# Folding the attention head weights in the search rounds of an earlier stage

### What does this kernel compute?

```python
# stage C
sim = jnp.einsum('bhnd,bhmd->bnm', Q, K) / (jnp.sqrt(jnp.float32(d)) * H)
k = max(1, int(n * TOP_K_RATIO))            # 153 of 512
topk_vals = jax.lax.top_k(sim, k)[0]
...
# stage E, 16 heads
q_hk = (hidden_q @ Wq.T).reshape(b, s, H, K)
q_big = jnp.einsum('bshk,hkq->bshq', q_hk, w_kc_q)
...
q_r = jnp.einsum('bshq,hqr->bhsr', q_big, W_qr)
k_r = jnp.einsum('bld,hdr->bhlr', kv_rope, W_kr)
scores = jnp.einsum('bhsr,bhlr->bhsl', q_r, k_r)
attn = jax.nn.softmax(scores, axis=-1)
ctx_c = jnp.einsum('bhsl,bld->bhsd', attn, kv_rope)
ctx_lat = jnp.einsum('bhsd,hkd->bshk', ctx_c, w_kc_kv)
out = ctx_lat.reshape(b, s, H * K) @ Wo.T
```

### What was edited?

The loop that folds the weights is taken out of stage E on all four engines that ran it. Its matmuls follow the similarity matmuls of stage C on TensorE. ScalarE's copies and VectorE's subtractions are put between the counts of the search, one head in three half rounds, from the third half round on; the 16 updates of X by VectorE move to one in three half rounds as well. The raw weights and the folded `w_qkw` lie where the operands of the similarity lay, and `w_g`, `w_u` and `w_wkr` get space of their own in stage C. The search loop of ScalarE, which was a loop on the chip, is written out. In stage E the first two loads of folded weights no longer wait for the zeros that GpSimd writes.

```diff
@@ buffers of stage C
+        w_g = m("w_g", [P, 2, 2, 2 * D], F32R)
+        w_u = m("w_u", [P, 2, E_R])
+        w_wkr = m("w_wkr", [P, 2, P])
+        m = mem("C1")
+        c_ctxT = m("c_ctxT", [P, B * S])
...
+        stack["C1"].close()
+
+        m = mem("C1")
+        w_blob = m("w_blob", [P, 2, 2, E_RAW])
+        w_qkw = m("w_qkw", [P, 2, 2, E_QKW], F32R)
+        stack["C1"].close()
@@ SyncE, stage C
+                sp.wait_ge(sem("c_sim_ps"), TILES)
+                c_blob_load(0)
+                c_blob_load(1)
+                for n in range(E_PAIRS):
+                    c_pair_store(n)
+                    if n + 2 < E_PAIRS:
+                        c_blob_load(n + 2)
@@ SyncE, stage E (the loop of e_blob_load and e_pair_store is taken out)
-                sp.wait_ge(sem("zeros"), 1)
+                for v in range(2):
+                    sp.wait_ge(sem(f"e_pair_kept{v}"), 32 * (E_PAIRS // 2))
                 for d in range(2):
                     e_qkw_load(d)
+                sp.wait_ge(sem("zeros"), 1)
@@ ScalarE, stage C
-                search_scalar(act, B, ROUNDS * B, c_sim, c_junk, c_tk[:, 3, :], c_tk[:, 4, :], TB)
+                def c_u_scalar(n):
+                    act.wait_ge(sem("e_u_ps"), n + 1)
+                    act.activation(w_u[:, n % 2, :], ps[:, 0, 0:E_R], ACT.Copy).then_inc(sem("e_u"), 1)
...
+                def c_qkw_scalar(n):
+                    d, u = divmod(n, 2)
+                    act.wait_ge(sem("e_mg_ps"), n + 1)
+                    if d >= 2 and u == 0:
+                        act.wait_ge(sem(f"e_pair_kept{d % 2}"), 32 * (d // 2))
+                    act.activation(w_qkw[:, d % 2, 0, 0:C * P].rearrange("p (c n) -> p c n", c=C)[:, :, u * E_R:(u + 1) * E_R],
+                                   ps[:, 1, 0:C * E_R].rearrange("p (c n) -> p c n", c=C), ACT.Copy).then_inc(sem("e_mg_hi"), 1)
+
+                def c_g_scalar(n):
+                    d, u = divmod(n, 2)
+                    act.activation(w_g[:, d % 2, 0, u * D:(u + 1) * D], ps[:, 2, :], ACT.Copy).then_inc(sem("e_mg_hi"), 1)
+
+                for h in range(2 * ROUNDS):
+                    c_count_scalar(h // 2, 2 + h % 2)
+                    n, part = divmod(h - W_FIRST, 3)
+                    if 0 <= n < E_HEADS:
+                        if part == 0:
+                            c_u_scalar(n)
+                        if part == 1:
+                            c_qkw_scalar(n)
+                            if n % 2:
+                                c_wkr_scalar(n // 2)
+                        if part == 2:
+                            c_g_scalar(n)
@@ VectorE, stage C
+                for h in range(2 * ROUNDS):
+                    n, part = divmod(h - W_FIRST, 3)
+                    for t in range(TB):
+                        c_count_vector(h, t)
+                        if t == 1:
+                            if part == 0 and 0 < n <= E_HEADS:
+                                c_g_vector(n - 1)
+                                if n % 2 == 0:
+                                    c_wkr_vector(n // 2 - 1)
+                            if part == 1 and 0 <= n < TILES:
+                                c_fold_vector(n)
+                            if part == 2 and 0 <= n < E_HEADS:
+                                c_qkw_vector(n)
@@ TensorE, stage C
+                for n in range(E_HEADS):
+                    d, u = divmod(n, 2)
+                    if u == 0:
+                        pe.wait_ge(sem(f"e_blob_in{d % 2}"), 32 * (d // 2 + 1))
+                    raw = w_blob[:, d % 2, u, :]
+                    kcq, wqr, wq, wkv, wo = (raw[:, a:b] for a, b in zip(E_CUTS, E_CUTS[1:]))
+                    for c in range(3):
+                        t = pe.matmul(ps[:, 0, 0:E_R], kcq[:, c * P:(c + 1) * P], wqr[:, c * E_R:(c + 1) * E_R], start=c == 0, stop=c == 2)
+                    t.then_inc(sem("e_u_ps"), 1)
+                    if n:
+                        pe.wait_ge(sem("e_mg"), 2 * n)
+                    pe.matmul(ps[:, 2, :], wkv, wo, start=True, stop=True)
+                    pe.wait_ge(sem("e_u"), n + 1)
+                    for c in range(C):
+                        t = pe.matmul(ps[:, 1, c * E_R:(c + 1) * E_R], wq[:, c * P:(c + 1) * P], w_u[:, n % 2, :], start=True, stop=True)
+                    t.then_inc(sem("e_mg_ps"), 1)
+                pe.wait_ge(sem("e_mg"), 2 * E_HEADS)
```

More of the change, by code:

```diff
@@ L156, in search_tries @@
             return n * (ROUNDS + 1) + r + 1
[L158 to L164, removed]
         def search_pool(pool, k, n, counted, low, even, odd, cand, cnt, take, w, kth, size):
@@ L246, in program @@
         m = mem("C")
[L247 to L251, removed]
         c_sim = m("c_sim", [P, TILES, S])
@@ L259, in program @@
         c_junk = [c_junks[:, j, :] for j in range(TILES)]
+        w_g = m("w_g", [P, 2, 2, 2 * D], F32R)
[3 more added lines that the diff above has]
+        c_ctxT = m("c_ctxT", [P, B * S])
+        c_ctx_hi, c_ctx_lo = m("c_ctx_hi", [P, B * S], F32R), m("c_ctx_lo", [P, B * S], F32R)
+        c_w = m("c_w", [P, 2, DC])
+        c_w_hi, c_w_lo = m("c_w_hi", [P, 2, DC], F32R), m("c_w_lo", [P, 2, DC], F32R)
+        c_qk_hi, c_qk_lo = m("c_qk_hi", [P, 2, 2, S], F32R), m("c_qk_lo", [P, 2, 2, S], F32R)
+        stack["C1"].close()
[3 more added lines that the diff above has]
+        stack["C1"].close()
         stack["C"].close()
@@ L269, in program @@
         m = mem("E")
-        e_blob = m("e_blob", [P, 2, E_RAW])
-        stack["E"].close()
-        m = mem("E")
         e_xs = m("e_xs", [P, 2, 2, 2, S], F32R)
-        e_wkr = m("e_wkr", [P, 2, P])
-        e_u = m("e_u", [P, 2, E_R])
         e_qkw = m("e_qkw", [P, 2, 2, E_QKW], F32R)
@@ L293, in program @@
         e_q2, e_k2 = e_xs[:, 0, :, :, :], e_xs[:, 1, :, :, :]
-        e_blobs = [e_blob[:, :, :], e_p[:, :, :, :].rearrange("p a t s -> p (a t s)")[:, 0:2 * E_RAW].rearrange("p (u n) -> p u n", u=2)]
         e_qkw_kept = nc.dram_tensor("e_qkw_kept", (E_HEADS // 2, P, 2, E_QKW), F32, kind="Internal").ap()
@@ L365, in _ @@
         def _(sp):
-            for name in ("e_blob_used", "e_blob_used", "e_mg", "e_pair_kept0", "e_pair_kept1"):
-                sp.sem_inc(sem(name), 1)
             sp.dma_start(X[:, 0:TB, :], inp["x"][:, 0:TB, :]).then_inc(sem("x_in"), 16)
@@ L393, in _, with c_blob_load, c_pair_store @@
                     sp.dma_start(dst, src).then_inc(sem("stage_in"), 16)
+                def c_blob_load(n):
+                    sp.dma_start(w_blob[:, n % 2, :, :], inp["l2_heads"][n]).then_inc(sem(f"e_blob_in{n % 2}"), 16)
+                    sp.dma_start(w_wkr[:, n % 2, :], inp["l2_wkr"][n]).then_inc(sem(f"e_blob_in{n % 2}"), 16)
+                def c_pair_store(n):
+                    sp.wait_ge(sem("e_mg"), 4 * (n + 1))
+                    sp.wait_ge(sem("e_pair_made"), n + 1)
+                    sp.dma_start(e_qkw_kept[n], w_qkw[:, n % 2, :, :].bitcast(F32)).then_inc(sem(f"e_pair_kept{n % 2}"), 16)
+                    sp.dma_start(e_g_kept[n], w_g[:, n % 2, :, :].bitcast(F32)).then_inc(sem(f"e_pair_kept{n % 2}"), 16)
+                sp.wait_ge(sem("c_sim_ps"), TILES)
[5 more added lines that the diff above has]
+                        c_blob_load(n + 2)
             if stages > 3:
@@ L403, in _ @@
                 sp.dma_start(e_sin[:, :, :], inp["sin"]).then_inc(sem("e_tables"), 16)
[L405 to L425, removed]
                 def e_qkw_load(d):
@@ L869, in _, with c_count_scalar @@
                     act.activation(c_a[:, n, :], c_sim[:, n, :], ACT.Sigmoid).then_inc(sem("c_e"), 1)
-                search_scalar(act, B, ROUNDS * B, c_sim, c_junk, c_tk[:, 3, :], c_tk[:, 4, :], TB)
+                cand, cnt = c_tk[:, 3, :], c_tk[:, 4, :]
+                def c_count_scalar(r, g):
+                    act.wait_ge(sem(f"search_try{g}"), search_tries(B, r))
+                    for j in range(g * TB, (g + 1) * TB):
+                        act.activation(c_junk[j], c_sim[:, j, :], ACT.Sign, bias=cand[:, j:j + 1], accum_out=cnt[:, j:j + 1])\
+                            .then_inc(sem(f"search_cnt{g}"), 1)
@@ new lines, in c_u_scalar, with c_wkr_scalar @@
+                def c_u_scalar(n):
+                    act.wait_ge(sem("e_u_ps"), n + 1)
+                    act.activation(w_u[:, n % 2, :], ps[:, 0, 0:E_R], ACT.Copy).then_inc(sem("e_u"), 1)
+                def c_wkr_scalar(d):
+                    act.wait_ge(sem(f"e_blob_in{d % 2}"), 32 * (d // 2 + 1))
+                    if d >= 2:
+                        act.wait_ge(sem(f"e_pair_kept{d % 2}"), 32 * (d // 2))
+                    act.activation(w_qkw[:, d % 2, 0, C * P:E_QKW], w_wkr[:, d % 2, :], ACT.Copy).then_inc(sem("e_wkr_hi"), 1)
@@ L923, in e_turned_scalar @@
                         act.activation(e_pT_hi[:, c, :], ps[:, 3 + (h * TB + c) % 3, :], ACT.Copy).then_inc(sem("pT_hi"), 1)
[L925 to L938, removed]
                 e_values_scalar(0)
@@ L1426, in _, with c_count_vector @@
```

(36 more changed lines are left out.)

### Where does the old version spend its time?

One profiled execution on the slowest core, in us unless ns is written; L12 is line 12 of the kernel. 1 busy time (PEld: TensorE's weight loads), 2 busy tenths in 40 slices (PEclk: granted clock), 3 DMA queues, 4 the chain that ended last, 5 costly groups with the idle time before them and its releaser, 6 DMA issues.

```text
span 3370.2 us, 38781 instructions
## 1 busy us (share of the span) xinstructions
PE 2406.1 (71%) x12378; PEld 1991.6 (59%) x12378; DVE 2313.4 (69%) x4028; ACT 1792.3 (53%) x3425; POOL 848.4 (25%) x2430
## 2 busy tenths in 40 slices
PE   3244545442600867999999997669999649999998
PEld 2133434332400755878787886557888547888887
DVE  7878898987599733767677766657777745445443
ACT  2659898998298113555555553145666424333332
POOL 1035555554055000322222221122232220000000
PEclk7677777766855867999999997579999879999999
DMA  4000000000000056444444441032222044233232
GB/s 175 16 1 0 1 0 1 0 0 0 14 0 0 19 225 205 140 123 140 132 131 134 138 116 34 13 87 58 57 57 60 23 172 157 94 101 112 94 107 72
DMA packets 93983, 253.77 MB, mean 75 GB/s; under 512 B 17692, under 2 KB 18972, under 8 KB 86628
## 3 DMA queue, kind: packets, MB, share of 16 engines
q1 hardware_dynamic: 91236, 243.00, 23.2%
q0 software_dynamic: 2560, 8.42, 0.7%
HBM read 162.20 MB, written 22.05 MB: 55 GB/s over the span
## 4 chain that ended last, share of the span: by engine, by line
PE 56%; DVE 24%; ACT 11%; issue 3%; POOL 3%; DMA 2%; SPq 1%; POOLq 0%; ACTq 0%; DVEq 0%; PEldq 0%
PE ps L92 14%; PE ps L94 13%; PE ps L93 13%; ACT b_junk L814 5%; DVE b_junk L1273 4%; PE ps L2170 3%; DVE c_junks L1431 3%; PE ps L2026 2%; PE ps L2005 2%; PE ps L2330 2%; ACT c_junks L163 1%; DVE g_pT_lo L1743 1%; PE ps L2160 1%; PE ps L2161 1%; DVE ln_stats L1113 1%
## 5 line engine op out<-in xcount | busy, mean ns | idle before, releaser
L814 ACT ACTIVATE b_junk<-b_z,b_tk 128x2048 int8<-128x2048 f32 x260 | 516.6, 1993 | 28.7 <-POOLq L574 25.2
L1273 DVE TENSOR_SCALAR_CACHE_REDUCE b_junk<-b_z,b_tk 128x2048 int8<-128x2048 f32 x156 | 360.5, 2342 | 42.4 <-POOL b_tk L590 41.7
L639 POOL TENSOR_SCALAR e_p<-e_p,e_st 128x512 f32<-128x512 f32 x256 | 172.7, 693 | 658.1 <-DVE e_st L1527 658.1
L917 ACT ACTIVATE e_p<-ps,e_st 128x512 f32<-128x512 f32 x256 | 173.6, 685 | 144.8 <-DVE e_st L1516 144.8
L2026 PE MATMUL ps<-b_tout,xT_hi 128*128 128x512 f32 x256 | 128.4, 502 | 139.1 <-DVE xT_lo L1289 139.1
L673 POOL TENSOR_SCALAR g_p<-g_p,g_st 128x128 f32<-128x128 f32 (+3 forms) x256 | 131.4, 532 | 315.4 <-DVE g_st L1724 315.4
L1522 DVE TENSOR_TENSOR e_pT_lo<-ps,e_pT_hi 128x512 fp32r<-128x512 f32 x256 | 173.8, 679 | 46.4 <-ACT e_pT_hi L923 42.7
L588 POOL TENSOR_SCALAR b_tk<-b_tk 128x1 f32<-128x1 f32 x364 | 121.2, 333 | 222.2 <-ACT b_junk L814 179.4
L1031 ACT ACTIVATE g_p<-ps,g_st 128x128 f32<-128x128 f32 (+3 forms) x256 | 131.5, 526 | 80.6 <-DVE g_st L1719 80.6
L1080 ACT ACTIVATE h_sg<-ps 128x512 f32<-128x512 f32 (+1 forms) x80 | 44.1, 551 | 243.4 <-PE ps L94 243.3
L1835 DVE TENSOR_TENSOR h_h<-ps,h_sg 128x512 f32<-128x512 f32 (+1 forms) x80 | 50.9, 636 | 171.7 <-ACT h_sg L1080 171.6
(11 more groups left out here) (469 smaller groups left out, 8349.3 us busy)
## 6 DMA issues: line engine op xcount, KB each, us to landing
h_w<-in_l_blob SPq DMA_DIRECT2D x80, 512.0 KB, 3.6
e_g<-e_g_kept SPq DMA_DIRECT2D x32, 1024.0 KB, 6.2
e_qkw<-e_qkw_kept SPq DMA_DIRECT2D x32, 640.0 KB, 4.3
h_w<-in_l_blob SPq DMA_DIRECT2D x80, 256.0 KB, 2.7
e_xs<-e_q_hi SPq DMA_DIRECT2D x128, 128.0 KB, 2.3
e_g_kept<-e_g SPq DMA_DIRECT2D x8, 1024.0 KB, 6.0
e_xs<-e_k_hi SPq DMA_DIRECT2D x64, 128.0 KB, 2.3
e_k<-e_k_hi SPq DMA_DIRECT2D x64, 128.0 KB, 2.3
```

What stands on the lines that cost most here:

```text
L814: act.activation(b_junk[:, g, :], b_z[:, i % 2, g, :], ACT.Sign, bias=cand[:, g:g + 1], scale=-1.0 if g == 1 else 1.0, accum_out=cnt[:, g: ...
L917: act.activation(e_p[:, h % 2, t, :], ps[:, (h * TB + t) % 3, :], ACT.Exp, bias=e_st[:, h % 2, t:t + 1], accum_out=e_st[:, h % 2, 4 + t:5 ...
L1273: dve.tensor_scalar(b_junk[:, g, :], b_z[:, i % 2, g, :], cand[:, g:g + 1], 0.0, ALU.is_ge, ALU.add, accum_out=cnt[:, g:g + 1])\
```

### How long did it take before?

| what | value |
|---|---|
| time, median of 3 runs | 3373.0 us (3371.02 to 3375.46) |
| time of the profiled execution | 3371.9 us |
| its span | 3370.2 us |
| TensorE busy | 2406.1 us, 71% |
| VectorE busy | 2313.4 us, 69% |
| ScalarE busy | 1792.3 us, 53% |
| GpSimd busy | 848.4 us, 25% |
| mean granted TensorE clock | 0.847 |
| 950 to 1050 us (search rounds of stage C): busy TensorE, VectorE, ScalarE | 0.00, 100.00, 99.42 us |
| 1200 to 1300 us (start of stage E): busy TensorE, VectorE, ScalarE | 71.14, 18.93, 19.19 us |
| the same stretch: granted clock, share of DMA engines busy | 0.60, 0.66 |

### Did it help?

Faster: a run takes 2.7% less time than it did.

The kernel takes 3285.24 us (median of 4 runs, 3277.57 to 3289.53), against 3374.23 us before (4 runs, 3371.02 to 3376.56): 0.9734 of the time, interval 0.9713 to 0.9755. That is 89.0 us less, where 78 had been forecast; 3285.2 lies 1 us above the low end of the range of 3284 to 3309.

A forecast was written before the change was run, and what follows sets the result against it. The prediction took the fold's waits to bound the head of stage E, and full ScalarE and VectorE to bound the search: 3373 - 104 + 26 = 3295 us, 8 times in 10 between 3284 and 3309.

The forecast's parts named there:

- 104 us go from the head of stage E: Head of stage E: transposes start 98.6 us earlier and 5.8 us of waiting for folded weights goes, 104 us in all.
- 26 us come back in the search: Search rounds of stage C: the fold's added work and waits on ScalarE and VectorE lengthen the search by 26 us.
- ScalarE's copies: Search on ScalarE: copies of 16 heads take 19 us and eight key weight copies 3 us, 22 us.
- Four us for waits between the engines: Search rounds: 4 us added for rounds in which ScalarE or VectorE waits for the other or for TensorE.
- about as much: Search on VectorE: subtracting the same planes at the same time costs about ScalarE's 22 us, on top of 16 row updates.
- The step to the slower side: Search: the ring misses three half rounds and stalls over 104 us; 7 us a head gives 3403 us; slower, chance 0.02.
- the ring: Search, each of 16 turns: VectorE's subtraction through TensorE to ScalarE's copy, taken to fit into three half rounds.
- The bound of 6.5 us a head: Search: a stall of 6.5 us a head or over in 16 turns exceeds the 104 us and makes the kernel slower.

### Why was the prediction right in its direction and 10 us too high?

**The main cause.** The fold is a chain of loads, products, copies and subtractions in which each step waits for the one before. In the search rounds of stage C, where TensorE and the transfers had nothing to do (before, TensorE was busy for 0.0 of 100 us there), this chain costs only the work that it adds to ScalarE and VectorE, the two full engines. Put behind the rounds instead of into them, with the same loads and the same written-out loops, the fold takes 88.4 us of its own, of which ScalarE and VectorE are busy for a fifth and TensorE for 67.7 us, and the kernel takes 3353.2 us; between the counts it lengthens the search by 16.6 us (147.2 to 163.8 us) and the kernel takes 3285.2 us. So sharing the rounds is worth 68.0 of the 89.0 us.

**The rest of the gain.** About 20 us (3373.0 to 3353.2 us) stay even when the fold stands in the open in stage C. At its old place the chain of waits began with 8.45 us of the first load, and ended with 5.07 us in which the last store landed and 3.89 us of the first read back. In stage C the first loads run under the rounds and the last stores under what follows. These three waits come to 17.4 us. How the 20 us divide was not tried.

**The step "104 us go from the head of stage E"** held. From the stage's first load to the first projection the kernel before took 117.4 us, the one after 14.3 us: 103.1 us less, of which 97.3 us are the transposes that start earlier and 5.8 us the read back. The forecast was 104.4 us. Of the missing 1.3 us, 1.2 are a rope that began later after the first load, since GpSimd waited 1.51 us for its sine table, where it had waited 0.34 us.

**The step "26 us come back in the search"** is the one that failed, as a size: the search, from the first count to the last, went from 147.7 to 163.8 us, so 16.1 came back. These 9.9 us are the miss of 10, as the other differences, 1.3 us above and the stages below, nearly cancel. Two terms made up the 26.

- ScalarE's copies were priced at their recorded times, 22 us. Those records overlap, and what an instruction adds to a full engine is its pitch, the distance from its start to the next one's. A copy of 512 columns is recorded with 0.58 us, but the next instruction starts 0.47 us after it; one of 256 with 0.37 and 0.27 us; one of 64 with 0.21 and 0.11 us. By starts, all the copies come to 16 x 0.85 + 8 x 0.20 = 15.2 us. The Trainium skill, in ScalarE: Activation LUTs, under What ACT_TABLE_LOAD costs, says that ACTIVATEs back to back overlap by about 93 ns; the trace of the changed kernel agrees, with 0.10 to 0.11 us, while with each wide copy made twice the records overlap by 0.18 to 0.19 us (0.66 us recorded, 0.47 to 0.48 us from start to start).
- Four us for waits between the engines didn't come. VectorE did not wait for any product or copy. ScalarE lost some 1.5 us by its starts, in eight turns in which its copy had to wait for a product of TensorE, which ran at a granted clock of 0.51 there, near the lower of its two levels; these lie within the 1.9 us that it has free beside VectorE, and lengthened nothing.

It also summed the search on ScalarE and gave VectorE only "about as much", and so missed which engine is the fuller. VectorE subtracts at 0.60 and 0.34 us, 16.6 us in all with the key weights, and its sum over the search, 162.7 us, is what it took, 162.6 us. The 16.6 us are also what the fold adds to the rounds (147.2 us with the fold behind them). With each subtraction made twice the search went to 179.0 us (15.2 more, by pitch 15.0), with each copy made twice to 173.7 us (9.9 more, by pitch 11.8 less some 2 that ScalarE had free). So the cost is work, on both engines at once, and not waits: had either engine had ample room, doubling its part would have cost next to nothing. Each of these two kernels ran once; their searches are read from the traces.

**The step to the slower side**, in which the ring from VectorE's subtraction through TensorE to ScalarE's copy doesn't fit into three half rounds, did not come about: VectorE never stood for it. But the ring has next to no slack. From the end of VectorE's last subtraction for one head to the end of TensorE's product for the next it takes 3.74 us (952.35 to 956.09, the end modelled), and in each of 15 turns ScalarE's copy starts only 0.03 or 0.17 us after that, so a ring longer by 0.2 us would have held up ScalarE in every turn (worked out, not tried). With the subtractions doubled ScalarE did stand 13.9 us in 15 waits, but there VectorE set the pace and ScalarE had that time to spare. The bound of 6.5 us a head for a slower kernel counted the 104 us alone; with the 22 us of copies beside the stall, 5.1 us a head would have been enough by the same terms ((104 - 22) / 16).

**Stages that the change doesn't touch** moved too, between -2.7 and +6.2 us in the profiled executions. The largest, stage F, took 118.4 us at a granted clock of 0.57 before and 124.6 us at 0.53 after, but 114.5 us at 0.60 with the fold behind the rounds, 114.7 us at 0.60 with the copies doubled and 118.5 us at 0.57 with the subtractions doubled, where its instructions are the same. In these five executions its time goes with the granted clock; which of the two leads was not tried. Its 6.2 us are more than the 4.4 us by which the profiled pair (84.6 us) falls short of the medians (89.0 us). Whether some part of them is the change's stays open.

### What carries over to other kernels?

A chain in which each engine waits for the next costs its length where it stands alone, and only its work where the engines are full anyway: look for a stage in which the bottleneck of the chain (here TensorE and the transfers) is idle, and price the move by what it adds to the engines that are full there. Price it by the distance between the starts of neighbouring instructions, not by recorded times, and do it for every full engine; the largest sum sets the stage. Give each link of the chain a gap of its own, far enough from the last that its input is there when the engine comes to it; here 3.74 us of ring just fit, and other spacings were not tried.

### What had not been expected

The recorded time of an instruction changed from kernel to kernel while its pitch hardly did. ScalarE's count had a median record of 706 ns before, 716 ns after, 742 ns with the fold behind the rounds and 826 ns with the copies doubled, with single ones up to 981 ns:

```profile
L867 ACT ACTIVATE c_junks<-c_sim,c_tk x208: 707/826/981, 937.9 to 1110.7; 128x512 bf16<-128x512 f32 x104
```

In the same run neighbouring counts start 0.70 to 0.71 us apart, as in the others (1004.39, 1005.10, 1005.80 us). So a longer record is no sign of slower work, and only starts tell what a full engine does. And the two engines that share the search turned out to have 162.7 and 161.6 us of work, so that neither has more than some 2 us free in rounds that take 163.8 us.
